# Second cross attention: keys queued before the bias, last head's values put in rows by products with a mask, parts summed one head later

**Profile.** How to read it: one execution, slowest core, us unless ns; L and a number is a source line. 1 busy time by engine, 2 the same in 40 slices (tenths; PEclk the granted TensorE clock), 3 DMA queues, 4 the chain that set the end, 5 groups by cost and what they waited for, 6 DMA issues and landing times. The chain is left out here.

```text
span 3077.0 us, 67321 instructions
## 1 busy us (share of the span) xinstructions
PE 2823.2 (92%) x24071; PEld 1866.5 (61%) x24071; DVE 1790.8 (58%) x3568; ACT 1514.7 (49%) x2408; POOL 754.1 (25%) x402
## 2 busy tenths in 40 slices
PE   7999999998978899998899999999998688999988
PEld 5555555555757566666456565556565584666678
DVE  3223323232243778775658888888888518888532
ACT  2333333333221688887346666666665233656521
POOL 2332231321000000000016666666666300000000
PEclk9999999999988899999899999999998698999979
DMA  6888778787806999995712222222222284565455
GB/s 210 284 274 250 248 261 253 258 250 237 275 2 231 409 386 391 379 380 186 282 40 67 62 67 62 64 61 67 64 65 70 80 255 113 147 154 146 108 203 185
DMA packets 329017, 578.89 MB, mean 188 GB/s; under 512 B 78641, under 2 KB 264834, under 8 KB 321666
## 3 DMA queue, kind: packets, MB, share of 16 engines
q1 hardware_dynamic: 328857, 576.59, 56.9%
HBM read 395.49 MB, written 181.05 MB: 187 GB/s over the span
## 5 line engine op out<-in xcount | busy, mean ns | idle before, releaser
L1666 POOL TENSOR_TENSOR l2x_sums<-l2x_sums,all_S 128x768 f32<-128x768 f32 (+1 forms) x208 | 508.5, 2445 | 192.5 <-ACT all_S L1943 184.8
L1848 DVE TENSOR_TENSOR all_S<-all_S,l2x_minus 128x1024 f32<-128x1024 f32 x224 | 399.7, 1788 | 2.6 <-ACT l2x_minus L1939 2.6
L1708 PE MATMUL l2x_key_bank<-ahead_ctx,early_nat_out 128*64 128x512 f32 (+1 forms) x1536 | 321.9, 540 | 0.0
L648 PE MATMUL prep_work<-prep_wv,prep_ctxT 128*128 128x512 f32 x688 | 300.3, 594 | 0.1
L1829 DVE TENSOR_TENSOR l2x_tops<-l2x_scores,l2x_tops 128x768 f32<-128x768 f32 (+1 forms) x208 | 223.6, 1075 | 117.6 <-PE l2x_scores L1724 117.6
L1268 DVE TENSOR_REDUCE l3x_rowmax<-l3x_scores 128x1 f32<-128x448 f32 x448 | 263.5, 623 | 39.6 <-PE l3x_scores L1188 38.1
L1343 ACT ACTIVATE l3x_pT<-l3x_turned 128x896 f32<-128x896 f32 x224 | 205.0, 917 | 163.9 <-PE l3x_turned L1196 160.7
L1943 ACT ACTIVATE all_S<-all_S 128x1024 f32<-128x1024 f32 x224 | 213.1, 952 | 96.4 <-DVE all_S L1848 96.4
L1739 PE MATMUL l2x_out<-all_S,l2x_values 128*64 128x128 f32 x3136 | 232.9, 291 | 26.9 <-ACT all_S L1943 16.2
L1099 ACT ACTIVATE all_S<-all_S,l1x_negmax 128x896 f32<-128x896 f32 x224 | 233.2, 1045 | 48.8 <-DVE l1x_negmax L1045 33.0
L1931 ACT COPY all_S<-l2x_scores 128x1024 f32<-128x1024 f32 x224 | 202.0, 902 | 93.0 <-PE l2x_out L1739 83.5
(11 more groups left out here) (664 smaller groups left out, 4471.9 us busy)
## 6 DMA issues: line engine op xcount, KB each, us to landing
l1x_bias<-in_fside_Bx16xSxS_dram SPq DMA_DIRECT2D x112, 896.0 KB, 6.9
scratch_k<-prep_kparts SPq DMA_DIRECT2D x84, 672.0 KB, 3.3
l1x_k_half<-scratch_k SPq DMA_DIRECT2D x32, 1568.0 KB, 9.9
keys_k<-scratch_k SPq DMA_DIRECT2D x32, 1176.0 KB, 7.4
l2x_values<-scratch_v SPq DMA_DIRECT2D x112, 256.0 KB, 2.6
scratch_k<-prep_kparts SPq DMA_DIRECT2D x56, 448.0 KB, 4.9
scratch_v<-prep_st_v SPq DMA_DIRECT2D x11, 2048.0 KB, 9.3
scratch_v<-prep_st_v SPq DMA_DIRECT2D x14, 1536.0 KB, 7.2
```

The source lines that it names most:

```text
L648: last = nc.tensor.matmul(w[:, h, :], ctxT[:, k, j * P:(j + 1) * P], wv2[:, k, h * 512:(h + 1) * 512], start=(k == 0), stop=(k == KT - 1))
L1666: nc.gpsimd.tensor_tensor(sums[odd][:, 0:n], sums[odd][:, 0:n], in_memory(u), ALU.add).then_inc(added, 1)
L1708: last = nc.tensor.matmul(keys_ps[u % 2][half * VW:(half + 1) * VW, 0:n], wk_cur[odd][:, k, :], ahead.piece[u // 2][:, k, c:c + n], start= ...
L1848: nc.vector.tensor_tensor(part, part, minus[:, :].unsqueeze(1).to_broadcast([P, blocks_of(u), P]), ALU.add).then_inc(shifted, 1)
```

**Old kernel.**

- time, median of 3 runs: 3072.79 us (3071.37 to 3079.43)
- profiled execution: its time, its span: 3078.74 us, 3077.0 us
- the stage l1x in the trace: about 984 to 1465 us
- TensorE, VectorE, ScalarE busy over the span: 92%, 58%, 49%
- one bias load (7 a head): 896 KB
- one half of a head's keys (2 a head): 1568 KB
- one half of a head's values (2 a head): 392 KB

**Computes.**

```python
q = ((hidden_states @ Wq.T + bq) * scaling).reshape(B, T, H, hd).transpose(0, 2, 1, 3)
k = (key_value_states @ Wk.T + bk).reshape(B, S, H, hd).transpose(0, 2, 1, 3)
v = (key_value_states @ Wv.T + bv).reshape(B, S, H, hd).transpose(0, 2, 1, 3)
scores = jnp.einsum('bhtd,bhsd->bhts', q, k) + bias
probs = jax.nn.softmax(scores, axis=-1)
attn = jnp.einsum('bhts,bhsd->bhtd', probs, v)      # (B, H, T, hd)
attn = attn.reshape(B, T, E)                        # heads and queries mixed into rows
return attn @ Wo.T + bo
```

**Modification.** For the layer 1 stage only:

- The first head's loads are queued as keys (first half), three biases, keys (second half), four biases, values. Before, keys came after three biases and after all seven.
- The sum of a head's parts and the division by the softmax sum are made in the next head: the product after group 1, the division before group 3. The last head's are made at its end.
- The last head's copies are split 10 on VectorE, 4 on ScalarE.
- ScalarE runs the 16 heads as straight code, not as a loop of four heads; TensorE and VectorE have head 0 in front of their loop.
- Heads 0 to 14 are stored and read back during the last head and turned by TensorE after its weighing. The last head's 128x16 values are spread over 128x256 with a mask, and a product with a second mask gives their columns.

```diff
+    by_last = by if heads == 1 else ["s" if c % 3 == 2 else "v" for c in range(GRP)]
...
+    def load_first_head(sp):
+        load_keys(sp, 0, 0, True)
+        for i in range(3):
+            load_bias(sp, 0, i, True)
+        load_keys(sp, 0, 1, True)
+        for i in range(3, GRP // 2):
+            load_bias(sp, 0, i, True)
+        for j in range(2):
+            load_values(sp, 0, j, True)
...
-    def tensor_head(pe, h, following):
+    def tensor_head(pe, h, following, first=False, beside=None):
...
             if c >= lag:
                 weigh(pe, h, c - lag)
-        if tiles > 1:
+            if tiles > 1 and c == 1 and not first:
+                sum_tiles(pe, h - 1)
+        if beside is not None:
+            beside(pe)
+        if tiles > 1 and not following:
             sum_tiles(pe, h)
...
             nc.vector.tensor_copy(out_parts[:, :], out_ps[:, 0:P]).then_inc(parts_ready, 1)
-            dve.wait_ge(summed, h + 1)
...
-    def vector_head(dve, h, following):
+    def vector_head(dve, h, following, first=False, beside=None):
         for c in range(GRP):
-            if by[c] == "v":
+            if tiles > 1 and c == 3 and not first:
+                dve.wait_ge(summed, h)
+                divide(dve, h - 1, sum_ps)
+                if beside is not None:
+                    beside(dve)
+            if copier(h, c) == "v":
                 copy_turned(dve, nc.vector.tensor_copy, h, c)
...
     def on_scalar(act):
-        if heads > 1:
-            turn = 4
-            with act.Fori(0, heads // turn) as g:
-                for j in range(turn):
-                    scalar_head(act, g * turn + j)
-        else:
-            scalar_head(act, 0)
+        for h in range(heads):
+            scalar_head(act, h)
...
-                    sp.dma_start(scr.att1.rearrange("h t e -> t h e"),
-                                 att[:, :].rearrange("t (h e) -> t h e", e=16)).then_inc(att_stored, 16)
+                    sp.dma_start(scr.att1[0:HEADS - 1].rearrange("h t e -> t h e"),
+                                 att[:, 0:D - 16].rearrange("t (h e) -> t h e", e=16)).then_inc(att_stored, 16)
...
+                    def turn_stored_heads(pe):
+                        pe.wait_ge(att_read, 16)
+                        for k in range(KT):
+                            nc.tensor.transpose(last_ps[:, k * P:k * P + STORED], att_rows[:, k * P:(k + 1) * P],
+                                                com.ident[0:STORED, 0:STORED])
+                    run.on_tensor(pe, beside=turn_stored_heads)
+                    pe.wait_ge(att_ready, 2)
+                    for k in range(KT):
+                        last = nc.tensor.matmul(last_ps[:, k * P + STORED:(k + 1) * P], last_spread[:, k * P:(k + 1) * P],
+                                                row_of[:, :], start=True, stop=True)
...
+                    def divide_last(dve, product, inverse, taken):
+                        nc.vector.scalar_tensor_tensor(att[:, D - 16:D], product[:, 0:16], inverse[:, 0:1],
+                                                       bb["bv"][:, D - 16:D], op0=ALU.mult,
+                                                       op1=ALU.add).then_inc(taken, 1)
+                    run.on_vector(dve, beside=add_stored, divide_last=divide_last)
+                    dve.wait_ge(places_ready, 2)
+                    nc.vector.tensor_tensor(last_spread[:, :].rearrange("p (b e) -> p b e", e=16),
+                                            att[:, D - 16:D].unsqueeze(1).to_broadcast([P, 16, 16]),
+                                            place_of[:, :].unsqueeze(2).to_broadcast([P, 16, 16]),
+                                            ALU.mult).then_inc(att_ready, 1)
```

More of the change, by code:

```diff
@@ L869, in head_stream, with copier, copies_done @@
     n_by = {e: by.count(e) for e in "vs"}
-    rank = [by[:c + 1].count(by[c]) for c in range(GRP)]
+    by_last = by if heads == 1 else ["s" if c % 3 == 2 else "v" for c in range(GRP)]
+    def copier(h, c):
+        return by_last[c] if isinstance(h, int) and h == heads - 1 else by[c]
+    def copies_done(h, c):
+        order = by_last if isinstance(h, int) and h == heads - 1 else by
+        return (h + 1) * n_by[order[c]] + order[:c + 1].count(order[c])
     more_scores = scores_ps is not None
@@ L929, in on_sync @@
             sp.sem_inc(copied[e], n_by[e])
-        load_head(sp, 0, 0, True)
-        if heads > 1:
+        if heads == 1:
+            load_head(sp, 0, 0, True)
+        else:
+            load_first_head(sp)
             load_head(sp, 1, None)
@@ L953, in turn @@
         pe.wait_ge(exp_done, h * GRP + c + 1)
-        b = c - 2 if c >= 2 else c - 2 + GRP
-        pe.wait_ge(copied[by[b]], (h + 1 if c >= 2 else h) * n_by[by[b]] + rank[b])
+        if c >= 2:
+            pe.wait_ge(copied[copier(h, c - 2)], copies_done(h, c - 2))
+        elif not (isinstance(h, int) and h == 0):
+            pe.wait_ge(copied[copier(h - 1, c - 2 + GRP)], copies_done(h - 1, c - 2 + GRP))
         for i in range(GC):
@@ L969, in weigh @@
             pe.wait_ge(out_taken, h + 1)
-        pe.wait_ge(copied[by[c]], (h + 1) * n_by[by[c]] + rank[c])
+        pe.wait_ge(copied[copier(h, c)], copies_done(h, c))
         for i in range(GC):
@@ L996, in tensor_head, with on_tensor @@
                 weigh(pe, h, c - lag)
-        if tiles > 1:
+            if tiles > 1 and c == 1 and not first:
[3 more added lines that the diff above has]
+        if tiles > 1 and not following:
             sum_tiles(pe, h)
-    def on_tensor(pe, before_scores=lambda pe, h: None):
+    def on_tensor(pe, before_scores=lambda pe, h: None, beside=None):
         if tiles > 1:
@@ L1009, in on_tensor @@
         if heads > 1:
-            with pe.Fori(0, heads - 1) as h:
+            before_scores(pe, 1)
+            tensor_head(pe, 0, True, first=True)
+            with pe.Fori(1, heads - 1) as h:
                 before_scores(pe, h + 1)
                 tensor_head(pe, h, True)
-        tensor_head(pe, heads - 1, False)
+        tensor_head(pe, heads - 1, False, first=heads == 1, beside=beside)
     def copy_turned(eng, copy, h, c):
@@ L1019, in copy_turned @@
         eng.wait_ge(weighed, h * GRP + c + 1)
-        copy(pT[c % ring][:, :], turned_ps[c % 2][:, 0:GW]).then_inc(copied[by[c]], 1)
+        copy(pT[c % ring][:, :], turned_ps[c % 2][:, 0:GW]).then_inc(copied[copier(h, c)], 1)
     def take_scores(dve, h, c):
@@ L1054, in leave, with divide @@
         dve.wait_ge(weighed, h * GRP + GRP + ring)
-        product = out_ps
         if tiles > 1:
-            product = sum_ps
             nc.vector.tensor_copy(out_parts[:, :], out_ps[:, 0:P]).then_inc(parts_ready, 1)
-            dve.wait_ge(summed, h + 1)
+        else:
+            divide(dve, h, out_ps)
+    def divide(dve, h, product):
         nc.vector.tensor_scalar(att[:, bass.ds(h * vw, vw)], product[:, 0:vw], inverse[:, 0:1], None,
                                 ALU.mult).then_inc(out_taken, 1)
-    def vector_head(dve, h, following):
+    def vector_head(dve, h, following, first=False, beside=None):
         for c in range(GRP):
-            if by[c] == "v":
+            if tiles > 1 and c == 3 and not first:
[4 more added lines that the diff above has]
+            if copier(h, c) == "v":
                 copy_turned(dve, nc.vector.tensor_copy, h, c)
@@ L1071, in vector_head, with on_vector @@
         leave(dve, h)
-    def on_vector(dve):
+    def on_vector(dve, beside=None, divide_last=None):
         if tiles > 1:
@@ L1085, in on_vector @@
         if heads > 1:
-            with dve.Fori(0, heads - 1) as h:
+            vector_head(dve, 0, True, first=True)
+            with dve.Fori(1, heads - 1) as h:
                 vector_head(dve, h, True)
-        vector_head(dve, heads - 1, False)
+        vector_head(dve, heads - 1, False, first=heads == 1, beside=beside)
+        if tiles > 1:
+            dve.wait_ge(summed, heads)
+            divide_last(dve, sum_ps, inverse, out_taken)
         dve.wait_ge(out_taken, heads + 1)
@@ L1100, in scalar_head @@
                                      accum_out=rowsum[:, c:c + 1]).then_inc(exp_done, 1)
-            if c >= 2 and by[c - 2] == "s":
+            if c >= 2 and copier(h, c - 2) == "s":
                 copy_turned(act, nc.scalar.copy, h, c - 2)
     def on_scalar(act):
-        if heads > 1:
-            turn = 4
-            with act.Fori(0, heads // turn) as g:
-                for j in range(turn):
-                    scalar_head(act, g * turn + j)
-        else:
-            scalar_head(act, 0)
+        for h in range(heads):
+            scalar_head(act, h)
     run.on_sync, run.on_tensor, run.on_vector, run.on_scalar = on_sync, on_tensor, on_vector, on_scalar
@@ L1414, in cross_attention_16 @@
         q_stack = ph.sb("q_stack", [rows, HEADS * P], BF16)
+        if not masked:
+            STORED = P - P // 16
+            att_rows, last_spread = ph.sb("att_rows", [STORED, D]), ph.sb("last_spread", [P, D])
```

(39 more changed lines are left out.)

**Outcome.** Run time stayed within half a per cent, down by 0.24%.

The kernel takes 3065.85 us (median of 8 runs, 3063.35 to 3067.87) against 3072.3 us before on the same chip: a ratio of 0.9976, 95% interval 0.9965 to 0.9987. That is 6.5 us, half of the 13.6 us that were forecast.

The account below looks back on a forecast made before the run. The prediction held the stage bound by its chain from maximum to maximum, transfers close behind. It summed 2.5 + 3.8 + 0.5 + 2 + 4.8 = 13.6 us, taking 3072.8 to 3059 us, range 3049 to 3070.

Parts of the forecast that it names:

- within 0.3%: Whole kernel: the time stays within 0.3% of the kernel before; chance 0.19.
- the faster one: Whole kernel: it becomes faster by over 0.3%; chance 0.76.
- First head's keys: First head's loads: queueing second-half keys earlier brings its maximum about 8 us sooner, most given back; 2.5 us gained.
- Straight code on ScalarE: ScalarE's head loop: straight code avoids a 1.28 us table load on the chain at three turns; 3.8 us gained.
- The later sum of the parts: Between heads: summing later brings little; with product and division in idle places, 0.5 us gained for all heads.
- The last head: Last head: with 4 copies on ScalarE instead of 10, TensorE's turns and weighing bound it; about 2 us less.
- the round trip: Stage's end: masked products and a copy-sized step replace storing and reading back all heads; 4.8 us gained.
- The rival that was priced: ScalarE's straight code: fetch stalls of 1.3 us at each of fifteen heads cost 19 us, giving 3078 us; slower, 0.05.

**Why the prediction was right in its direction and half in its size.**

**The main cause of the measured time.** The changed stage became 13.6 us shorter (482.0 to 468.4 us), as forecast, but l2x, the cross attention of layer 2, became 4.6 us longer (885.4 to 890.0) without a line of it being touched. The changed stage's code is longer on TensorE, so the loop over head pairs in l2x begins at instruction 8202 of the compiled program instead of 7536. At two of its five turns TensorE now waits 3.7 to 3.8 us for its next instruction, not 2.3 to 2.9, and then runs partly at 1.2 GHz instead of 2.4 (granted clock 0.66 over 10 us). With 28 idle instructions that move this loop to place 8230, l2x took 883.2 us and the kernel 3062.0 us against 3075.3: 13.3 us (8.6 to 17.2 by the interval), about the whole of the stage's gain. With the old ending put back the loop lay at 8195, TensorE waited twice at each turn, l2x took 906.1 us and the kernel 3086.8; moved to 8230, 883.4 and 3065.1. That pair differs in 35 idle instructions alone and shows that the place of the loop alone can cost this stage over 20 us. For 8202 it is the lengths of the waits that show it: at 8202 and 8204 four of ten turns waited 3.7 to 4.1 us, at 7536 and 8230 none of 25 more than 3.2.

The size of l2x's loss is less sure than its cause. Single executions of l2x took 882.3 to 885.4 us with the loop at 7536 (three profiles), 883.2 and 883.4 at 8230, 890.0 at 8202 and 886.9 at 8204, so the loss lies between 1.5 and 7.7 us. Part of this spread is the clock, which falls after some waits of the usual length too: in the profile of the kernel before, waits of 2.30, 2.63 and 2.81 us left 0.83 over 10 us, waits of 2.67 and 2.69 left 1.00.

Nor do the stages add up to the medians. The span of the repeated kernel before and that of the kernel after differ by 10.2 us (3073.0 and 3062.8), the medians by 6.5. The 3.7 us between are no more than executions of one kernel differ by (3063.35 to 3067.87 us after), and no run shows where they lie. The measured 3065.85 us lies inside the forecast range of 3049 to 3070, but as 0.24% faster it falls in the case "within 0.3%", which was given a chance of 0.19, not in the faster one, given 0.76.

**The step that failed** was one the sum did not name: that the stages behind keep their times. The forecast counted only what the change does inside its stage, and 3072.8 less 13.6 us gave 3059; the longer turns of l2x's loop, 4.6 us in the profiles, had no term.

The Trainium skill describes such waits in Runtime: NRT & Kernel Launch, section Instruction fetch mechanics: instructions come in blocks of 16 KiB, fetched ahead in sequence, and a taken branch to a block that is not held has to wait for its fetch. The traces agree: 2.02 MB in 123 instruction transfers are 16.4 KB each, with the loop at 8195 there are five transfers more, one for each turn, and the turns wait 2.2 to 4.2 us. Why 8202 is a worse place than 7536 or 8230 is not shown.

**The terms of the sum.**

- First head's keys: 2.5 us were counted for loading them ahead of four of the biases; none can be told when this order was changed alone (the second head's maximum 64.68 us after the stage's start, 64.85 and 64.67 in two profiles of the kernel before). The mechanism was half right: the first maximum comes 7.3 us sooner, and since the transfers run at 420 GB/s as before, a wait of 6.1 us appears at the second head's keys. What was wrong is the remainder. The sum put the landing of the second half of the second head's keys near 1033 us (its own 984 + 48 makes 1032), 2 us before they were used at 1035. They landed at 1035.4 us, 51.5 us after the stage's start, and were used at once; with the new order alone they landed 51.4 us after it. So there was nothing to gain.
- Straight code on ScalarE: 3.8 us were counted for three table loads of 1.28 us. Between the maxima of the second and the last head the kernel became 4.5 us shorter: the three loads (3.8), 0.3 us of the second head's period and a small rest at the loop's turns. With the loop put back for 12 heads, two loads and 0.3 us returned.
- The later sum of the parts: 0.5 us were counted, none found. A plain head takes 26.80 us with and without it. That exponentials and copies on ScalarE, not the sum, set when the early turns start is what the wait of 0.27 us for ScalarE's copy suggests; it was not tried.
- The last head: 2 us were counted for the new split of copies, and 2.3 came (25.7 to 23.4 us from the last maximum to the weighing's end; the split was not run alone, but with the old ending put back and the split kept it was 22.7). For the round trip 4.8 were counted and 5.2 came.
- Not foreseen: the output product behind it takes 1.1 us instead of 2.1, since TensorE no longer stands idle for 6 us in front of it and is granted its full clock (0.99 instead of 0.50; with the old ending put back 2.08 us at 0.50 again). That makes the end of the stage 8.5 us shorter, where 2 + 4.8 = 6.8 were counted, and with the over-sized first term and the sum of the parts the stage's 13.6 us came out right by compensation, which is luck.

**The rival that was priced**, stalls of ScalarE's straight code at every head, did not happen: from one head's maximum to the next it is 26.76 to 26.81 us, as in the plain heads before. Waits for code did occur, in another stage and on another engine.

**What stays open.** The feed-forward step of layer 1 (l1f) takes 20.1 to 20.4 us in the three profiles with the new ending and 18.3 to 18.4 in the five with the old one; in those three its granted clock falls to 0.53 to 0.61 in one stretch of 3 us. Why was not tried. The self-mixing step in front of it (l1a) does not make up for this: the two together take 71.4, 73.4 and 74.1 us with the new ending, 69.7 and 69.8 with the old ending put back, and 72.1 before. So part of the 5.5 us that the ending gains in its stage goes back there: with the loop of l2x at 8230 in both, the kernel with the new ending is only 3.1 us faster than the one with the old (3062.0 and 3065.1, the intervals overlap). Which starts of a loop are bad was not tried beyond the five places named here.

**What to carry to other kernels.**

A change to one stage moves the code of every later stage. After a change, compare the times of the stages that it does not touch, and look at the loop turns for waits that nothing releases. Take a repeat of the kernel before: a stage of 885 us differed by 3 us between executions of the same code here. A wait for a transfer that is cut in a stage whose transfers already run without a gap comes back at the next transfer, as 6.1 us for 6.5 did here: move bytes out of the way, not only their order. A round trip that leaves TensorE idle costs the wait (5.2 us here) and then the clock of what follows (1.0 us here).

**What the runs showed of the hardware that was not expected.**

- The turn of a loop of about 2,150 TensorE instructions costs 2.3 to 3.1 us of waiting where the loop begins at instruction 7536 or 8230 of the compiled program, up to 4.1 us at some turns where it begins at 8202 or 8204, and, where it begins at 8195, a second wait of 2.0 to 2.5 us after two products at every turn.
- Such a wait is often paid twice. In the 10 us around the two long waits of 3.80 and 3.66 us TensorE's granted clock was 0.66, part of them at 1.2 GHz instead of 2.4. But length alone does not decide: it was 0.83 around waits of 3.90 and 4.13 us in another kernel, 0.83 around waits of 2.30, 2.63 and 2.81 us, and 1.00 around waits of 2.67 and 2.69 us.
- A loop on ScalarE that makes only exponentials and copies loads its table again at every turn (1283 ns); the straight code behind the loop, which makes the same, loaded none.
